# Second attention of a two-layer network: fp32 exponentials turned, halves taken out of PSUM by two engines, division on GpSimd, late weights split in pieces

## The chip, the cores and the metric

One Trainium2 chip, all 8 of its NeuronCores, one program in one launch. Each core computes half of the rows (128 of 256) of one of four sequences; the cores don't exchange data. The metric is the device time of the slowest core in microseconds. Engines are PE (TensorE), DVE (VectorE), ACT (ScalarE), POOL (GpSimd) and SP (which here only issues transfers).

## The reference

Two layers on x of shape (4, 256, 256). The change touches only the attention of the second layer and the splitting of weights of its feed-forward:

```python
# second attention: 16 heads, 4 key groups, head dimension 128; h = layernorm(x), ctx = context tokens
q, k, v = h @ wq, h @ wk, h @ wv            # k, v: 4 groups of 128
k_ctx, v_ctx = ctx @ wk_ctx, ctx @ wv_ctx
q, k, k_ctx = rms_norm(q), rms_norm(k), rms_norm(k_ctx)     # with weights
q, k = rope(q), rope(k)
K, V = concat(k_ctx, k), concat(v_ctx, v)   # 512 keys, each group serves 4 heads
scores = q @ K.T / sqrt(128) + mask         # causal on the last 256 keys
x = x + (softmax(scores) @ V) @ wo
# second feed-forward: base gate/up/down plus 8 experts of low rank (A, B), top 2 chosen
```

## The kernel before

Every large product is made in bf16 with its operands split into a high half (the value in bf16) and a low half (value minus high half, in bf16). A tile of fp32 words is a pair of bf16: the upper two bytes of a word are the high half, and `split_in_place` (L811, a subtraction of two SBUF inputs) writes the low half over the lower two. `TERMS` are the three products high·high, high·low, low·high.

`second_attention` has one instruction list for each engine, written out by hand, with semaphores between. Its four key groups u each have four heads h and four key tiles k of 128 keys (`NKT` = 4). For a group:

- PE `scores(u, h)`: three matmuls of 512 columns (L1200) and a mask matmul (L1201) into a PSUM bank of the head.
- DVE `maxima(u, s)` for head pair s: two reductions (L1082), then the bias as one product of two words a lane (L1084), which releases ACT.
- ACT `exps(u, h)` (L1006): the exponentials as fp32 words into `Pr`, with their sum.
- DVE `scale(u, s)`: reciprocal of the sums (L1089), two scalings by it in place (L1091); DVE `split(u, s)`: two splits (L811).
- PE `spread(u, k)` (L1215): for both halves x and four heads, eight bf16 transposes into one bank, waiting at k = 0 for all splits of the group (`s_lo`).
- ACT or DVE `out_of(u, k)` (L1014, L1103): one copy of 1024 bf16 words out of that bank; `BY_DVE` and `FETCHED` say which engine and with which count.
- PE `product(u, k)` (L1228): three matmuls into bank 6, over the four key tiles; ACT copies the result as high half (L1031), DVE `attended` takes the low half (L1108).
- PE `output(u)` (L1242): twelve matmuls into bank 7; after the last, DVE copies `XO` (L1135), which starts the second feed-forward.

PE's order for a group is spread 0 and 1, scores of heads 2 and 3 of the next group, product 0, spread 2, product 1, spread 3, scores of heads 0 and 1 two groups on, products 2 and 3, and the output of the group before. Seven warming matmuls (`keep_warm`, L85) stand ahead of the first group, ten ahead of the second.

POOL splits keys (`s_ktlo`) and queries, makes the last two groups' queries (`turn_queries`, L959, L961 and a split), splits the own tokens' values V between those two, and then splits the late weights in six instructions (`split_weights`): WB of the experts in two halves of 3584 columns, WD of 1792, WDA of 2048 and 1536, WDB of 1024. These weights are loaded during the attention and used by `second_ffn`, which waits for both halves of WB (`HAVE["WB1"]`) before its first experts and for WDA (`HAVE["WDA1"]`) at its third step.

Of the kernel before, what the change touches and what calls it, by code (L numbers as in the profile page):

```python
# [12 lines left out]
P = 128  # L13
# [106 lines left out]
LATE_PARTS = (("WB0", "WB", 0, 1), ("WB1", "WB", 1, 2), ("WD", "WD", 0, MT1), ("WDA0", "WDA", 0, 4), ("WDA1", "WDA", 4, MT1), ("WDB", "WDB", 0, ET1))  # L120


def setup(p):
# [40 lines left out]
    order = [n for n, _ in WEIGHTS] + [n for n, *_ in LATE_PARTS]  # L164
    p.HAVE = {n: i + 1 for i, n in enumerate(order)}
# [729 lines left out]
def second_attention(p):  # L895
# [3 lines left out]
    with ExitStack() as c:  # L899
# [13 lines left out]
        Pr = sb("Pr", [P, 2, REP1, NKT * P, 2], BF16)  # L913
# [27 lines left out]
        with nc.Block() as block:  # L941
# [5 lines left out]
            def _(g):  # L947
# [15 lines left out]

                queries(0)
# [3 lines left out]
                for t in range(TB):  # L968
                    g.wait_ge(s_vout, t + 1)
                    split_in_place(g, p.V[:, TB + t, :, :]).then_inc(s_vlo, 1)  # L970
                turn_queries(3)
                split_weights(p, g, "WB0 WB1 WD WDA0 WDA1 WDB")

            @block.scalar
            def _(act):
# [28 lines left out]
                def exps(u, h):  # L1004
                    act.wait_ge(s_nb, 2 * u + h // 2 + 1)
# [682 lines left out]
```

## Time and profile before

| what | us |
|---|---|
| median of 3 runs | 237.96 |
| range of the runs | 237.71 to 240.78 |
| span of the profiled execution, slowest core (core 1) | 236.9 |
| the median less that span, what lies around it | 1.0 |
| spans of the 8 cores | 229.8 to 236.9 |
| second attention's first maxima to `XO` copied, on core 1 | 116.66 to 186.71 |

The profile is one execution, read on its slowest core, and starts of instructions are counted from the start of that span. For the profiled execution no time of its own is listed beside the span; the lowest of the three runs is 0.8 above it. Matmuls are pipelined, so the length of a single one is longer than its share in a row of them; a timeline row gives the length of the whole row. Idle time of an engine that nobody waits for costs nothing.

### The profile page before, as it was taken

What the parts mean: (1) busy time and instruction counts of PE and PEld (TensorE: products, weight loads), DVE (VectorE), ACT (ScalarE), POOL (GpSimd) and SP (SyncE); (2) the same over time, 40 slices, a digit from 0 to 9 for tenths busy, and PEclk for the clock granted to TensorE, in tenths of its full rate; (3) what the DMA queues carried; (4) which work ended last, traced back from release to release, by engine and by line L of the source; (5) the groups of instructions that cost most, each with busy time, mean ns of one, the idle gap of its engine ahead of it and who ended that gap; (6) DMA issues with size and microseconds to landing.
All of it is one profiled execution on the core that took longest, in us unless ns stands there. A gap on an engine that the chain in (4) does not pass through costs nothing. (4 is left out here: it accounts for less than half of the span.)

```text
span 236.9 us, 3675 instructions; the slowest of 8 cores (229.8 to 236.9 us)
## 1 busy us (share of the span) xinstructions
PE 190.8 (81%) x1427; PEld 128.5 (54%) x1427; DVE 174.9 (74%) x320; ACT 98.4 (42%) x190; POOL 91.6 (39%) x77
## 2 busy tenths in 40 slices
PE   6398899978487796698990870469998899999995
PEld 2186566453345443397640530135755588988882
DVE  4668878659934868589899999996885476376664
ACT  2202799463250425134660342117494646332221
POOL 8991647899002003001889999920000000000000
PEclk9758999999967899999998597577999999999999
DMA  5899999800000000499910000000000000000000
GB/s 133 259 301 344 299 291 317 287 22 3 0 0 0 0 0 3 120 320 305 376 55 0 3 0 0 0 0 0 3 0 3 1 0 3 0 4 0 3 0 22
DMA packets 11607, 20.60 MB, mean 87 GB/s; under 512 B 1732, under 2 KB 7494, under 8 KB 11334
## 3 DMA queue, kind: packets, MB, share of 16 engines
q1 hardware_dynamic: 10374, 19.48, 25.8%
q10 hardware_dynamic: 928, 0.79, 1.3%
q0 software_dynamic: 288, 0.10, 0.4%
q8 instruction: 11, 0.18, 0.3%
q14 instruction: 6, 0.05, 0.1%
HBM read 20.33 MB, written 0.13 MB: 86 GB/s over the span
## 5 line engine op out<-in xcount | busy, mean ns | idle before, releaser
L811 POOL TENSOR_TENSOR kv_room<-kv_room 128x512 bf16<-128x512 f32 x8 | 9.1, 1155 | 48.7 <-DVE kv_room L1071 17.0
L1228 PE MATMUL c<-ropeT,kv_room 128*128 128x512 bf16 x48 | 13.1, 398 | 11.0 <-DVE ropeT L1103 10.5
L452 DVE TENSOR_REDUCE NM<-pair 128x2 bf16<-128x512 f32 (+1 forms) x24 | 15.8, 688 | 5.2 <-PE pair L567 3.1
L1014 ACT ACTIVATE ropeT<-c 128x1024 bf16<-128x1024 bf16 x12 | 11.9, 1025 | 18.6 <-PE c L1215 18.6
L1558 PE MATMUL d<-zm,WB 128*128 128x256 bf16 x168 | 19.3, 273 | 0.3 <-DVE zm L1434 0.3
L1558 PEld LDWEIGHTS d<-zm,WB 128*128 128x128 bf16 x168 | 16.3, 98 | 2.3 <-issue 0.5
L1215 PE MATMUL c<-identb,Pr 128*128 128x128 bf16 x128 | 9.8, 232 | 9.3 <-DVE Pr L811 9.3
L811 DVE TENSOR_TENSOR Pr<-Pr 128x512 bf16<-128x512 f32 x16 | 17.1, 1123 | 0.0
L1091 DVE TENSOR_SCALAR Pr<-Pr,rs 128x512 f32<-128x512 f32 x16 | 16.2, 1051 | 0.3
L1200 PE MATMUL c<-kv_room,QT 128*128 128x512 bf16 x48 | 15.4, 441 | 0.4 <-ACT Pr L1006 0.3
L1006 ACT ACTIVATE Pr<-c,bias,rq 128x512 f32<-128x512 f32 x16 | 12.3, 781 | 8.1 <-DVE bias L1084 8.1
L1215 PEld LDWEIGHTS c<-identb,Pr 128*128 128x128 bf16 x128 | 8.5, 104 | 12.2 <-DVE Pr L811 10.7
L1228 PEld LDWEIGHTS c<-ropeT,kv_room 128*128 128x128 bf16 x48 | 4.3, 101 | 16.1 <-DVE ropeT L1103 10.9
L811 POOL TENSOR_TENSOR WB<-WB 128x3584 bf16<-128x3584 f32 x2 | 12.7, 6383 | 0.0
L1082 DVE TENSOR_REDUCE nm<-c 128x1 f32<-128x512 f32 x16 | 10.5, 682 | 2.4 <-PE c L1201 2.2
L1084 DVE TENSOR_TENSOR bias<-nm,rq 128x2 f32<-128x2 f32 x8 | 11.8, 1472 | 0.3
L79 ACT ACT_TABLE_LOAD x8 | 10.3, 1283 | 3.6 <-issue 3.4
L1573 PE MATMUL d<-WQ,WDA 128*128 128x256 bf16 x84 | 10.3, 272 | 0.0
L85 PE MATMUL pair<-warm 128*128 128x512 bf16 x26 | 8.0, 466 | 1.3 <-POOL warm L281 1.3
L375 ACT ACTIVATE kv_room<-pair 128x512 f32<-128x512 f32 x15 | 8.0, 618 | 2.5 <-PE pair L591 2.5
L811 POOL TENSOR_TENSOR WQ<-WQ 128x4096 bf16<-128x4096 f32 x1 | 7.0, 7018 | 4.9 <-DMA WQ<-WQ_in 4.9
L1573 PEld LDWEIGHTS d<-WQ,WDA 128*128 128x128 bf16 x84 | 8.2, 98 | 1.0
(299 smaller groups left out, 487.2 us busy)
## 6 DMA issues: line engine op xcount, KB each, us to landing
WB<-WB_in SPq DMA_DIRECT2D x1, 3584.0 KB, 15.9
WQ<-WQ_in SPq DMA_DIRECT2D x1, 2048.0 KB, 16.4
WO<-WO_in SPq DMA_DIRECT2D x1, 2048.0 KB, 21.0
WG<-WG_in SPq DMA_DIRECT2D x1, 1792.0 KB, 15.6
WDA<-WDA_in SPq DMA_DIRECT2D x1, 1792.0 KB, 23.2
raw<-w12T_in SPq DMA_DIRECT2D x1, 1408.0 KB, 15.5
WA<-WA_in SPq DMA_DIRECT2D x1, 1024.0 KB, 23.5
WD<-WD_in SPq DMA_DIRECT2D x1, 896.0 KB, 19.1
```

The source lines that it names most:

```text
L452: v.tensor_reduce(out, src, AX.X, ALU.max, negate=True).then_inc(s_fa, 1)
L811: return g.tensor_tensor(half(words, 1), words_f32(words), half(words, 0), ALU.subtract)
L1006: act.activation(words_f32(Pr[:, u % 2, h, :, :]), Sb(h)[:, :], ACT.Exp, bias=bias[:, u % 2, h:h + 1], scale=rq[:, 1, REP1 * u + h:REP1 * ...
L1014: act.activation(PTs[:, i % 4, :, :], pairs(turned(u, k)), ACT.Copy).then_inc(s_ev, 1)
L1082: ch.add(v.tensor_reduce(nm[:, u % 2, h:h + 1], Sb(h)[:, :], AX.X, ALU.max, negate=True))
L1084: v.tensor_tensor(bias[:, u % 2, 2 * s:2 * s + 2], nm[:, u % 2, 2 * s:2 * s + 2], rq[:, 1, REP1 * u + 2 * s:REP1 * u + 2 * s + 2], ALU.mul ...
L1091: v.tensor_scalar(words_f32(Pr[:, u % 2, h, :, :]), words_f32(Pr[:, u % 2, h, :, :]), rs[:, u % 2, h:h + 1], None, ALU.mult).then_inc(s_p, 1)
L1200: pe.matmul(Sb(h)[:, :], half(QT[:, REP1 * u + h, :, :], x), half(p.KT[:, u, :, :], y), start=(i == 0), stop=False)
L1215: mm = pe.transpose(out[:, x * CH + h * P:x * CH + (h + 1) * P], half(Pr[:, u % 2, h, k * P:(k + 1) * P, :], x), p.identb[:, :])
L1228: mm = pe.matmul(bank[6][:, :], half(p.V[:, k, u * HD1:(u + 1) * HD1, :], y), PTs[:, i % 4, x, :], start=(k == 0 and n == 0), stop=(k == N ...
L1558: mm = pe.matmul(lora(m, w), half(p.WB[:, w, t, m * P:(m + 1) * P, :], x), zm[:, y, w, t, :], start=(i == 0), stop=(i == 3 * ET1 - 1))
L1573: mm = pe.matmul(ranks(t), half(p.WDA[:, m, t * P:(t + 1) * P, :], x), HW[:, y, m, :], start=(m == 0 and i == 0), stop=(m == MT1 - 1 and i ...
```

## The change

- The exponentials stay whole fp32 (`E` in place of `Pr`). DVE no longer scales or splits them: it makes the reciprocal of the sums (`inverse`) and POOL multiplies by it in place (`share`, one tensor_scalar of 128x512 a head).
- PE turns four fp32 tiles for a key tile (identity in fp32). ACT copies the high half out of PSUM (`high`), DVE subtracts it from the same bank for the low half (`low`). Products wait for `s_plo`.
- The bias is one tensor_scalar a head (`shift`), and ACT waits for each head's.
- DVE takes the low halves of V from PSUM (`value_lows`), which POOL did.
- POOL splits the late weights in 29 pieces (`LATE_PIECES`: 16 of WB of 448 columns, 4 of WD, 7 of WDA, 2 of WDB of 512), seven for each of the groups 1 to 3 between the divisions, the last eight behind them.
- PE's ten warming matmuls ahead of the second group go; `output(u-1)` stands ahead of the last product of its group, and the output of group 2 ahead of the last group's products.

The diff, cut:

```diff
-LATE_PARTS = (("WB0", "WB", 0, 1), ("WB1", "WB", 1, 2), ("WD", "WD", 0, MT1), ("WDA0", "WDA", 0, 4), ("WDA1", "WDA", 4, MT1), ("WDB", "WDB", 0, ET1))
+LATE_PIECES = ([("WB", w, t, n) for w in range(2) for t in range(ET1) for n in range(2)] + [("WD", m, min(m + 2, MT1)) for m in range(0, MT1, 2)]
+       + [("WDA", m, m + 1) for m in range(MT1)] + [("WDB", t, t + 2) for t in range(0, ET1, 2)])
...
-  part = {n: (w, i0, i1) for n, w, i0, i1 in LATE_PARTS}
...
-    w, i0, i1 = part.get(n, (n, 0, None))
-    g.wait_ge(p.loaded[w], 16)
-    split_in_place(g, p.weight[w][:, i0:i1]).then_inc(p.split_done, 1)
+    g.wait_ge(p.loaded[n], 16)
+    split_in_place(g, p.weight[n]).then_inc(p.split_done, 1)
+
+
+def split_late(p, g, pieces):
+
+  for name, *at in LATE_PIECES[pieces]:
+    g.wait_ge(p.loaded[name], 16)
+    if name == "WB":
+      w, t, n = at
+      words = p.WB[:, w, t, n * HID1 // 2:(n + 1) * HID1 // 2, :]
+    else:
+      words = p.weight[name][:, at[0]:at[1]]
+    split_in_place(g, words).then_inc(p.split_done, 1)
...
-    Pr = sb("Pr", [P, 2, REP1, NKT * P, 2], BF16)
+    E = sb("E", [P, 2, REP1, NKT * P])
...
-    turned = lambda u, k: bank[(4, 5, 4, 5)[k] if u < KV1 - 1 else (4, 5, 1, 2)[k]][:, :].bitcast(BF16)
-    pairs = lambda r: r.rearrange("p (x n) -> p x n", x=2)
-
-    BY_DVE = lambda u, k: (u, k) == (KV1 - 1, 1) or (k == 3 and u != KV1 - 2)
-    FETCHED = {(u, k): sum(BY_DVE(w, j) == BY_DVE(u, k) for w in range(KV1) for j in range(NKT) if (w, j) <= (u, k))
-         for u in range(KV1) for k in range(NKT)}
+    turned = lambda u, k: bank[(4, 5, 4, 5)[k] if u < KV1 - 1 else (4, 5, 1, 2)[k]]
...
+        def share(u, s):
+          g.wait_ge(s_sum, 2 * u + s + 1)
+          for h in (2 * s, 2 * s + 1):
+            g.tensor_scalar(E[:, u % 2, h, :], E[:, u % 2, h, :], rs[:, u % 2, h:h + 1], None, ALU.mult).then_inc(s_p, 1)
+
         queries(0)
...
         turn_queries(2)
-        for t in range(TB):
-          g.wait_ge(s_vout, t + 1)
-          split_in_place(g, p.V[:, TB + t, :, :]).then_inc(s_vlo, 1)
+        share(0, 0)
+        share(0, 1)
         turn_queries(3)
-        split_weights(p, g, "WB0 WB1 WD WDA0 WDA1 WDB")
+        done = 0
+        for u in range(1, KV1):
+          share(u, 0)
+          split_late(p, g, slice(done, done + 5))
+          share(u, 1)
+          split_late(p, g, slice(done + 5, done + 7))
+          done += 7
+        split_late(p, g, slice(done, None))
...
         def exps(u, h):
-          act.wait_ge(s_nb, 2 * u + h // 2 + 1)
-          act.activation(words_f32(Pr[:, u % 2, h, :, :]), Sb(h)[:, :], ACT.Exp, bias=bias[:, u % 2, h:h + 1],
+          act.wait_ge(s_nb, REP1 * u + h + 1)
+          act.activation(E[:, u % 2, h, :], Sb(h)[:, :], ACT.Exp, bias=bias[:, u % 2, h:h + 1],
                  scale=rq[:, 1, REP1 * u + h:REP1 * u + h + 1], accum_out=sm[:, u % 2, h:h + 1]).then_inc(s_e, 1)
-        def out_of(u, k):
+        def high(u, k):
           i = NKT * u + k
...
             act.wait_ge(s_pv, i - 3)
-          act.activation(PTs[:, i % 4, :, :], pairs(turned(u, k)), ACT.Copy).then_inc(s_ev, 1)
+          act.activation(PTs[:, i % 4, 0, :], turned(u, k)[:, :], ACT.Copy).then_inc(s_phi, 1)
...
           values(s)
+        exps(1, 0)
+        exps(1, 1)
         for u in range(KV1):
-          for s in range(2):
-            for k in (2 * s, 2 * s + 1):
-              if not BY_DVE(u, k) and (u, k) != (KV1 - 2, 3):
-                out_of(u, k)
-            if u + 1 < KV1:
-              exps(u + 1, 2 * s)
-              exps(u + 1, 2 * s + 1)
-          if u == KV1 - 2:
-            out_of(u, 3)
+          for k in range(NKT):
+            high(u, k)
+          if u + 1 < KV1:
+            exps(u + 1, 2)
+            exps(u + 1, 3)
+          if u + 2 < KV1:
+            exps(u + 2, 0)
+            exps(u + 2, 1)
           act.wait_ge(s_pv, NKT * (u + 1))
...
-        def maxima(u, s):
+        def peak(u, h):
+          v.wait_ge(s_s, REP1 * u + h + 1)
+          ch.add(v.tensor_reduce(nm[:, u % 2, h:h + 1], Sb(h)[:, :], AX.X, ALU.max, negate=True))
+
+        def shift(u, s):
+          ch.wait()
           for h in (2 * s, 2 * s + 1):
-            v.wait_ge(s_s, REP1 * u + h + 1)
-            ch.add(v.tensor_reduce(nm[:, u % 2, h:h + 1], Sb(h)[:, :], AX.X, ALU.max, negate=True))
-          ch.wait()
-          v.tensor_tensor(bias[:, u % 2, 2 * s:2 * s + 2], nm[:, u % 2, 2 * s:2 * s + 2],
-                  rq[:, 1, REP1 * u + 2 * s:REP1 * u + 2 * s + 2], ALU.mult).then_inc(s_nb, 1)
-
-        def scale(u, s):
+            v.tensor_scalar(bias[:, u % 2, h:h + 1], nm[:, u % 2, h:h + 1], rq[:, 1, REP1 * u + h:REP1 * u + h + 1], None, ALU.mult).then_inc(s_nb, 1)
+
+        def inverse(u, s):
           v.wait_ge(s_e, REP1 * u + 2 * s + 2)
-          ch.link(v.reciprocal(rs[:, u % 2, 2 * s:2 * s + 2], sm[:, u % 2, 2 * s:2 * s + 2]))
-          for h in (2 * s, 2 * s + 1):
-            v.tensor_scalar(words_f32(Pr[:, u % 2, h, :, :]), words_f32(Pr[:, u % 2, h, :, :]), rs[:, u % 2, h:h + 1], None, ALU.mult).then_inc(s_p, 1)
-
-        def split(u, s):
-          for h in (2 * s, 2 * s + 1):
-            v.wait_ge(s_p, REP1 * u + h + 1)
-            split_in_place(v, Pr[:, u % 2, h, :, :]).then_inc(s_lo, 1)
-
-        def out_of(u, k):
+          v.reciprocal(rs[:, u % 2, 2 * s:2 * s + 2], sm[:, u % 2, 2 * s:2 * s + 2]).then_inc(s_sum, 1)
+
+        def low(u, k):
           i = NKT * u + k
-          v.wait_ge(s_kT, i + 1)
-          if i >= 4:
-            v.wait_ge(s_pv, i - 3)
-          v.tensor_copy(PTs[:, i % 4, :, :], pairs(turned(u, k))).then_inc(s_evd, 1)
+          v.wait_ge(s_phi, i + 1)
+          v.tensor_tensor(PTs[:, i % 4, 1, :], turned(u, k)[:, :], PTs[:, i % 4, 0, :], ALU.subtract).then_inc(s_plo, 1)
+
+        def value_lows(t):
+          v.wait_ge(s_vout, t + 1)
+          words = p.V[:, TB + t, :, :]
+          v.tensor_tensor(half(words, 1), bank[4 + t][:, :], half(words, 0), ALU.subtract).then_inc(s_vlo, 1)
...
         v.wait_ge(s_rq, 1)
-        maxima(0, 0)
-        maxima(0, 1)
         for i in range(2):
-          scale(0, i)
-          split(0, i)
-        maxima(1, 0)
+          peak(0, 2 * i)
+          peak(0, 2 * i + 1)
+          shift(0, i)
+        inverse(0, 0)
+        value_lows(0)
+        inverse(0, 1)
+        value_lows(1)
+        peak(1, 0)
+        peak(1, 1)
+        shift(1, 0)
         for u in range(KV1):
+          low(u, 0)
+          low(u, 1)
           if u + 1 < KV1:
-            maxima(u + 1, 1)
-            scale(u + 1, 0)
-            if BY_DVE(u, 3):
-              out_of(u, 3)
-            split(u + 1, 0)
-            scale(u + 1, 1)
-            split(u + 1, 1)
-            if u + 2 < KV1:
-              maxima(u + 2, 0)
-          else:
-            out_of(u, 1)
-            out_of(u, 3)
+            peak(u + 1, 2)
+            peak(u + 1, 3)
+            shift(u + 1, 1)
+            inverse(u + 1, 0)
+          low(u, 2)
+          low(u, 3)
+          if u + 2 < KV1:
+            peak(u + 2, 0)
+          if u + 1 < KV1:
+            inverse(u + 1, 1)
+          if u + 2 < KV1:
+            peak(u + 2, 1)
+            shift(u + 2, 0)
           attended(u)
...
           if k == 0:
-            pe.wait_ge(s_lo, REP1 * u + REP1)
+            pe.wait_ge(s_p, REP1 * (u + 1))
             if u == 0:
-              pe.wait_ge(s_vout, TB)
-          last = (u, k - 2) if k >= 2 else (u - 1, k + 2)
+              pe.wait_ge(s_vlo, TB)
           if i >= 2 and (u < KV1 - 1 or k < 2):
-            pe.wait_ge(s_evd if BY_DVE(*last) else s_ev, FETCHED[last])
-          out = turned(u, k)
-          for x in range(2):
-            for h in range(REP1):
-              mm = pe.transpose(out[:, x * CH + h * P:x * CH + (h + 1) * P], half(Pr[:, u % 2, h, k * P:(k + 1) * P, :], x), p.identb[:, :])
+            pe.wait_ge(s_plo, i - 1)
+          for h in range(REP1):
+            mm = pe.transpose(turned(u, k)[:, h * P:(h + 1) * P], E[:, u % 2, h, k * P:(k + 1) * P], p.identf[:, :])
           mm.then_inc(s_kT, 1)
...
             pe.wait_ge(s_olo, u)
-          pe.wait_ge(s_evd if BY_DVE(u, k) else s_ev, FETCHED[u, k])
+          pe.wait_ge(s_plo, i + 1)
           if u == 0 and k == 0:
             pe.wait_ge(p.ctx_sems["vlo"], TB)
-            pe.wait_ge(s_vlo, TB)
             pe.wait_ge(s_xq, 1)
...
         for u in range(KV1 - 1):
-          if u == 1:
-            keep_warm(p, pe, bank[7][:, :], 10)
           spread(u, 0)
...
           product(u, 2)
-          if u == KV1 - 2:
+          if u >= 1:
             output(u - 1)
           product(u, 3)
-          if 1 <= u < KV1 - 2:
-            output(u - 1)
         for k in range(NKT):
           spread(KV1 - 1, k)
+        output(KV1 - 2)
         for k in range(NKT):
           product(KV1 - 1, k)
-        output(KV1 - 2)
         output(KV1 - 1)
```

## Rows read from the trace of the kernel before

**Rows 1.** the page's first line: span of the slowest core

```profile
span 236.9 us, 3675 instructions; the slowest of 8 cores (229.8 to 236.9 us)
```

**Rows 2.** busy us and count of each engine by stretch, then granted clock, DMA share, GB/s

```profile
131.30:158.30 27.00, 14.33 (x70) 6.82 (x70) 26.86 (x19) 6.71 (x12) 24.22 (x6) 0.74 0.00 1
158.30:169.70 11.40, 11.33 (x76) 6.92 (x77) 9.26 (x21) 6.60 (x12) 0.00 (x0) 0.85 0.00 1
169.70:178.70 9.00, 7.87 (x66) 4.75 (x64) 7.45 (x16) 7.39 (x13) 0.00 (x0) 1.00 0.00 0
178.70:187.00 8.30, 7.47 (x68) 5.12 (x68) 3.19 (x5) 4.04 (x6) 0.00 (x0) 1.00 0.01 2
```

**Rows 3.** timeline of PE: start us, length us, line, instruction [idle before <-releaser]

```profile
97.23 0.66 PE L1143 MATMUL c<-identf,xn 128*128 128x128 f32 x4
...
122.27 0.84 PE L1200 MATMUL c<-kv_room,QT 128*128 128x512 bf16 x3
...
131.41 1.89 PE L1215 MATMUL c<-identb,Pr 128*128 128x128 bf16 x16 [6.69 <-DVE Pr L811]
...
136.80 0.81 PE L1228 MATMUL c<-ropeT,kv_room 128*128 128x512 bf16 x3
...
160.84 1.49 PE L1200 MATMUL c<-kv_room,QT 128*128 128x512 bf16 x3
...
168.39 1.52 PE L1242 MATMUL c<-WO,room 128*128 128x256 bf16 x12
169.75 1.05 PE L1215 MATMUL c<-identb,Pr 128*128 128x128 bf16 x16
```

**Rows 4.** timeline of POOL

```profile
53.02 6.17 POOL L811 TENSOR_TENSOR WG<-WG 128x3584 bf16<-128x3584 f32 x1
...
116.86 2.53 POOL L959 TENSOR_TENSOR QX<-QX,ropeQ 128x512 f32<-128x512 f32 x2
...
121.83 1.23 POOL L811 TENSOR_TENSOR kv_room<-kv_room 128x512 bf16<-128x512 f32 x1
...
124.81 3.11 POOL L959 TENSOR_TENSOR QX<-QX,ropeQ 128x512 f32<-128x512 f32 x2
...
130.73 12.73 POOL L811 TENSOR_TENSOR WB<-WB 128x3584 bf16<-128x3584 f32 x2
```

**Rows 5.** timeline of DVE

```profile
54.45 4.76 DVE L480 TENSOR_SCALAR mean<-mean 128x3 f32<-128x3 f32 x1
...
113.65 1.41 DVE L939 TENSOR_TENSOR ropeT<-c,ropeQ 64x512 f32<-64x512 f32 x2
...
116.66 1.43 DVE L1082 TENSOR_REDUCE nm<-c 128x1 f32<-128x512 f32 x2
118.12 1.29 DVE L1084 TENSOR_TENSOR bias<-nm,rq 128x2 f32<-128x2 f32 x1
...
132.56 4.80 DVE L1084 TENSOR_TENSOR bias<-nm,rq 128x2 f32<-128x2 f32 x1
...
143.58 7.03 DVE L1091 TENSOR_SCALAR Pr<-Pr,rs 128x512 f32<-128x512 f32 x2
...
186.29 0.42 DVE L1135 COPY XO<-c 128x256 f32<-128x256 f32 x1 [1.63 <-PE c L1242]
```

**Rows 6.** groups by line and shape, POOL and DVE: count | busy us, mean ns | idle

```profile
L811 POOL TENSOR_TENSOR kv_room<-kv_room 128x512 bf16<-128x512 f32 x8 | 9.1, 1155 | 48.7 <-DVE kv_room L1071 17.0 <-POOLq L258 16.2 <-DVE kv_room L882 14.8
...
L961 POOL TENSOR_TENSOR QT<-QX 128x512 f32<-128x512 f32 x2 | 2.6, 1302 | 0.2
...
L322 POOL CAST CTS<-CT 128x512 bf16<-128x512 f32 x1 | 0.6, 599 | 0.0
...
L1108 DVE TENSOR_TENSOR room<-c,room 128x512 bf16<-128x512 f32 x4 | 2.8, 688 | 2.6 <-ACT room L1031 2.6
```

**Rows 7.** timeline of ACT

```profile
122.20 0.79 ACT L1006 ACTIVATE Pr<-c,bias,rq 128x512 f32<-128x512 f32 x1
...
178.12 0.60 ACT L1031 ACTIVATE room<-c 128x512 bf16<-128x512 f32 x1 [0.91 <-PE c L1228]
```

More of the change, by code:

```diff
@@ L163, in setup @@
     p.split_done, p.out_stored = p.sems(p.top, "split_done out_stored")
-    order = [n for n, _ in WEIGHTS] + [n for n, *_ in LATE_PARTS]
-    p.HAVE = {n: i + 1 for i, n in enumerate(order)}
+    p.HAVE = {n: i + 1 for i, n in enumerate([n for n, _ in WEIGHTS] + [n for n, *_ in LATE_PIECES])}
     kinds = "v vout vlo k sq ms rms inv diag rep rs kt ktlo".split()
@@ L916, in second_attention @@
         (s_var, s_sd, s_xn, s_dch, s_tr, s_hhi, s_hlo, s_tab, s_kp, s_ksq, s_kms, s_krms, s_kinv, s_kdiag, s_krep, s_krot, s_kt, s_ktlo, s_v, s_vout, s_vlo, s_lo,
-         s_qp, s_qsq, s_qss, s_qrms, s_rq, s_qt, s_qtlo, s_xq, s_late, s_s, s_nb, s_e, s_p, s_kT, s_ev, s_evd, s_pv, s_ohi, s_olo, s_y) = \
+         s_qp, s_qsq, s_qss, s_qrms, s_rq, s_qt, s_qtlo, s_xq, s_late, s_s, s_nb, s_e, s_sum, s_p, s_kT, s_phi, s_plo, s_pv, s_ohi, s_olo, s_y) = \
             p.sems(c, "var6 sd6 xn6 dch6 tr6 hhi6 hlo6 tab6 kp6 ksq6 kms6 krms6 kinv6 kdiag6 krep6 krot6 kt6 ktlo6 v6 vout6 vlo6 lo6 "
-                      "qp6 qsq6 qss6 qrms6 rq6 qt6 qtlo6 xq6 late6 s6 nb6 e6 p6 kT6 ev6 evd6 pv6 ohi6 olo6 y6")
+                      "qp6 qsq6 qss6 qrms6 rq6 qt6 qtlo6 xq6 late6 s6 nb6 e6 sum6 p6 kT6 phi6 plo6 pv6 ohi6 olo6 y6")
         UPD = [(x, w, k) for x, w in TERMS for k in range(KD)]
@@ L1545, in shares @@
                     mm.then_inc(s_wp, 1)
-                pe.wait_ge(p.split_done, p.HAVE["WB1"])
+                pe.wait_ge(p.split_done, p.HAVE["WB"])
                 def experts(m):
@@ L1585, in _ @@
                         pe.wait_ge(s_bev, MT1)
-                        pe.wait_ge(p.split_done, p.HAVE["WDA1"])
+                        pe.wait_ge(p.split_done, p.HAVE["WDA"])
                     if m >= 2:
```

## Prediction

> **What bounds the kernel now.** I began with the page's first line: the slowest core's span is 236.9 us [rows 1]. The time is 237.96 us in the median of three, 1.0 us above that span; I take this 1.0 us as what lies around the span, and since the span belongs to one execution, my sum is made on the span and 1.0 is added again. A measurement of this kernel can tell about 2% from no change, 4.8 us.
>
> Next the windows over the second attention, cut where PE begins to turn the exponentials of each of the four key groups [rows 2]. The first stretch is 27.0 us long, the next two 11.4 and 9.0, though the work of a group is the same each time. In the long one DVE is busy for 26.86 of 27.00 us and POOL for 24.22, while PE is busy for 14.33; in the others POOL is idle. So the time is lost while POOL works, and DVE is the engine that looks full.
>
> The DVE timeline shows how [rows 5]. The product of two words a lane (L1084) takes 4.80 us at 132.56 and ends at 137.4; two scalings (L1091) take 7.03 us. On POOL the two halves of WB are split from 130.73 in 12.73 us, 6.4 us each [rows 4]: the first ends at 137.1, where that DVE product ends. A tensor_scalar on three words a lane, L480, runs from 54.45 for 4.76 us to 59.21, and POOL's split of WG from 53.02 to 59.19 [rows 4, 5]. So a DVE instruction with two SBUF inputs, or a tensor_scalar within SBUF, stands until the POOL instruction under way has ended. A DVE instruction that reads PSUM doesn't: L939 takes 1.41 us for two at 113.65, and two maxima (L1082) 1.43 at 116.66 although POOL works at L959 from 116.86 [rows 4, 5]. DVE isn't full of work, it waits behind POOL's long splits. PE waits in turn: at 131.41 it had been idle for 6.69 us for DVE's L811 [rows 3].
>
> The Trainium skill says the same of the port pair that the two engines share ("SBUF — State Buffer", section on the two separate sides: whichever starts first has the pair for the whole instruction). It also says ("VectorE: DVE Perf Modes", Mode 2×_2P) that a one-source instruction takes both ports only where the outermost dimension that isn't one is even or equal; a tensor_scalar on one word a lane, as the change's `shift` is, has no such dimension and would not be held. Rows show three words held and none with one; if one word isn't held, the sum below is shorter by 0.6 us.
>
> **The change, part by part.** *The exponentials' path.* DVE loses per group four scalings and four splits: 0.88 and 1.35 us a pair without POOL, far more with it. It gains four subtractions out of PSUM (`low`); L1108 has that form and takes 0.69 us [rows 6], with a following one 0.6 later. The bf16 pair copies of 1024 words become 512-word copies of 0.60 us on ACT as L1031 [rows 7]. PE turns four fp32 tiles for a key tile where it turned eight bf16: four fp32 (L1143) take 0.66 us, sixteen bf16 1.05, so eight 0.6 [rows 3]. I take 0.43 us a key tile in a row of them at full clock for either: no change.
>
> *The division on POOL* (`share`). POOL has never run it in this trace. Bounds for one of 128x512: the cast L322, one input, 0.60 us; L961, two inputs, 1.30 [rows 6]. It has one tensor input like the cast, so I take the value near it, 0.65. (The Trainium skill, "GPSIMD Engine Reference", Engine selection, advises VectorE for elementwise work but calls one-input instructions on GpSimd roughly line-rate. By its factor of 2 for two inputs the sum would be the rival at 1.3.)
>
> *The late weights.* A piece of WB is 448 columns; 512 columns take 1.155 us in the mean of eight, some beside DVE [rows 6], and 3584 take 6.37 [rows 4], 0.80 for 448 by proportion. I take 0.92 for a piece, five 4.6, bounds 0.80 and 1.15. These pieces are now interleaved: two divisions, five pieces, two divisions, two pieces for each group from the second. PE can't turn a group until its last division, so the pieces that were beside the path now stand on it. What they buy is that no DVE instruction is held for over some 1.3 us.
>
> *Forward pass, on the slowest core's clock.* Until POOL begins the split of V at 121.83 nothing differs [rows 4]. That split goes to DVE (two of 0.69, reading PSUM), which is waiting for ACT there. The first two exponentials are done by then; POOL divides them 121.85 to 123.15. The fourth starts at 122.20 and lasts 0.79 [rows 7], with its sum and the inverse 123.4; POOL divides to 124.7. PE turns from 124.75 instead of 131.41. POOL then turns queries until 130.3 at the latest (3.11 us as at 124.81 [rows 4], then 1.30 and 1.16 [rows 6]). Meanwhile DVE has the maxima of the next group by 125.6; `shift` may stand twice behind POOL, to 127.2; exponentials to 128.2, high halves (0.60, then 0.5) to 129.3, low to 130.1, two maxima to 131.35, shift and inverse to about 131.4. Not held, it would be 131.1 or less.
>
> From there POOL sets the pace. From that inverse to the turning of the group: 2 × 0.65 + 4.6 + 2 × 0.65 = 7.2 us. From the turning of a group to the first inverse of the next, with PE at full clock: copy 0.6 after 0.6 of turning, first low 1.9, second 2.5, two maxima 3.75, shift and inverse 4.2; scores of two heads (0.79 each, from L1200's 0.84 for three of the four) are done before their maxima. POOL has two pieces in that time and idles for over 2 us, so this shift is not held. The other shift (of heads 0 and 1, two groups on) may be held for up to 2 us, and is covered by POOL's five pieces, during which nothing else needs it.
>
> PE idles about 4.6 us before the second group and 2 before the later ones. After 6.69 us idle it turned sixteen tiles in 1.89 us instead of 1.05 [rows 3], and the stretch of 158.3 to 169.7 had a granted clock of 0.85 with L1200 at 1.49 us instead of 0.84 [rows 2, 3]. At 1.2 GHz the second step's turnings and scores take 4.7 us, and the step 5.8. I take 5.8 for it, 4.8 for the next, and 0.5 more at the end.
>
> Last group: turning 1.72, the output of group 2 (1.52 for twelve at L1242, 1.33 in a row), four products (0.81, then 0.65) end at 5.8; copy 0.60, low 0.69, output 1.45, XO copy 0.42, with the gaps between them 9.1 us. Before it was 8.0 from 178.7, since the output of group 2 stood behind the products and covered the copy and low.
>
> Sum: 131.4 + 3 × 7.2 + 5.8 + 4.8 + 9.1 + 0.5 = 173.2, where XO is copied at 186.29 + 0.42 = 186.7 now [rows 5]. Gain 13.5 us. What follows (50.2 us of the last feed-forward) is unchanged. POOL finishes its last eight pieces of about 1.04 at some 174, ahead of where the last part's PE needs WDA; WB's sixteen pieces are done in group 3. Covered if that holds; if WDA were late, each piece would cost its 1.04. Span 223.4, time 224.5.
>
> **Rivals.** *A: a division costs what a two-input instruction does.* Every 0.1 us costs 3 × 4 × 0.1 + 0.2 = 1.4 us. At 1.0 the gain is 8.6 (229.4), at 1.3 it is 4.4 (233.6). For it: every tensor_tensor of that size on POOL is at 1.15 to 1.3 [rows 6]. Against: the cast.
>
> *B: POOL is cheaper or PE stays at full clock.* With division 0.60, pieces of 0.80, no clock loss and no held shift: 131.1 + 3 × 6.4 + 2 × 4.2 + 9.1 = 167.8, gain 18.9, 219.1. For it: no idle stretch of PE is as long as the 6.69 us of now. Against: 4.6 us ahead of the second group remains.
>
> *C, slower than before: PE stays at 1.2 GHz through the whole attention.* The change takes away ten warming matmuls and leaves PE idle in each group. PE's work from 124.75 at full clock is some 31.5 us (turning 16 × 0.43, scores 10 × 0.79, products 16 × 0.65, outputs 4 × 1.33 and 0.9 for the residual); at 1.2 GHz 63 us with nothing overlapped, ending at 187.8 beside 186.7, so 239.0. It decides only when PE at half clock has more work in a group (about 17 us) than POOL's step plus DVE's (11.4). For it: 0.74 in the first stretch. Against: 1.00 in two others with short gaps [rows 2]. The Trainium skill ("TensorE: Matmul & The Clock Gate", PE-mode transpose) says that turnings don't count as activity like matmuls; here the scores and products stand between them.
>
> *D, slower too: POOL is held by DVE at its divisions*, and each takes 1.8 us: gain −2.6, 240.6. Then the change would only have moved the holding from one engine to the other. From 1.6 us on it is slower than before. For it: L959 at 124.81 took 3.11 instead of 2.53 with DVE scaling beside it [rows 4]. Against: after the change DVE's large instructions read PSUM.
>
> **How the numbers follow.** Forecast (219.5 to 227.5) 0.62; A 0.20 (half of it beyond 231); B 0.08; C 0.05; D 0.05. The best case is 219.1 and A at 1.1 is 230.8: the range 219.5 to 231.0 leaves out a tenth for the rest of A, C and D, and a little of B. Faster by over 2% (under 233.2): forecast, B and nearly all of A, 0.89; within 2%: the rest of A and most of C, 0.07; slower by over 2% 0.04 (part of C and D).
>
> **What would show it.** In the profile after: first turning at about 124.8, and the next about 14, 12 and 12 us apart; 16 POOL divisions of 0.6 to 0.7 us, each last pair right before PE's turning and named as its releaser; pieces of 0.85 to 1.0; no DVE instruction over 2 us in the attention; XO copied at about 173. Wrong if divisions take over 1 us, if PE's releaser at a turning is DVE, or if the clock stays at half in most of the attention.

## The result

The changed kernel is slower: 242.76 us in the median of four (242.23 to 244.19) against 237.84 for the kernel before, ratio 1.0255 with the 95% interval [1.0204, 1.0306]. Forecast was 224.5, with a range of 219.5 to 231.0. The slowest core's span is 240.9 us in the profiled execution [rows 1 has 236.9]. Any kernel here has some executions that are one or two per cent slower, with one die's cores at a lower clock; ratios with their intervals are taken between executions that are not, against runs of the kernel before made beside each experiment, while medians are of all executions.

The quantity on which the rest hangs is the stretch from the first maxima (L1082, after L1098) to the end of the `XO` copy, which can be read on every core; below it is called the stretch. It doesn't carry the scatter of the cores' starts, nor what comes behind it. Behind it lie 50.1 to 50.5 us to the end of the span on every core of every kernel here, except in e1 and e10. The stretches are:

| kernel | stretch, us, lowest to highest of 8 cores |
|---|---|
| before | 68.4 to 70.1 |
| changed | 71.5 to 73.6 |
| forecast for the changed | 56.5 |

From the page and the groups by shape of the changed kernel, the line that answers to [rows 1], POOL's divisions, and the DVE group in the place of the 4.80 us of [rows 5]:

```profile
span 240.9 us, 3557 instructions; the slowest of 8 cores (233.5 to 240.9 us)
...
L972 POOL TENSOR_SCALAR E<-E,rs 128x512 f32<-128x512 f32 x16 | 24.8, 1561 | 9.5 <-DVE rs L1107 9.5
...
L1103 DVE TENSOR_SCALAR bias<-nm,rq 128x1 f32<-128x1 f32 x16 | 2.7, 209 | 0.3
```

A division takes 1.56 us, not 0.65, and 1.56 is above the upper bound of 1.30 that the prediction set. No bias instruction is held: 0.34 us for two. POOL's timeline over groups 0 to 3 (the groups are counted from 0), and PE's (start, length, line, instruction, idle before and its releaser):

```profile
122.59 6.19 POOL L972 TENSOR_SCALAR E<-E,rs 128x512 f32<-128x512 f32 x4
...
134.40 3.10 POOL L972 TENSOR_SCALAR E<-E,rs 128x512 f32<-128x512 f32 x2 [0.68 <-DVE rs L1107]
137.47 4.50 POOL L821 TENSOR_TENSOR WB<-WB 128x448 bf16<-128x448 f32 x5
141.94 3.10 POOL L972 TENSOR_SCALAR E<-E,rs 128x512 f32<-128x512 f32 x2
145.01 1.83 POOL L821 TENSOR_TENSOR WB<-WB 128x448 bf16<-128x448 f32 x2
151.22 3.11 POOL L972 TENSOR_SCALAR E<-E,rs 128x512 f32<-128x512 f32 x2 [4.38 <-DVE rs L1107]
...
168.15 3.10 POOL L972 TENSOR_SCALAR E<-E,rs 128x512 f32<-128x512 f32 x2 [4.49 <-DVE rs L1107]
...
176.00 3.10 POOL L972 TENSOR_SCALAR E<-E,rs 128x512 f32<-128x512 f32 x2
```

```profile
128.83 1.63 PE L1234 MATMUL c<-identf,E 128*128 128x128 f32 x8 [3.38 <-POOL E L972]
...
145.10 1.97 PE L1234 MATMUL c<-identf,E 128*128 128x128 f32 x8 [6.93 <-POOL E L972]
146.86 1.49 PE L1222 MATMUL c<-kv_room,QT 128*128 128x512 bf16 x3
...
161.92 1.97 PE L1234 MATMUL c<-identf,E 128*128 128x128 f32 x8 [4.70 <-POOL E L972]
...
179.16 3.67 PE L1234 MATMUL c<-identf,E 128*128 128x128 f32 x16 [6.94 <-POOL E L972]
...
188.73 1.53 PE L1260 MATMUL c<-WO,room 128*128 128x256 bf16 x12 [1.42 <-DVE room L1122]
```

The reader is to see one chain. The first inverse of group 1 releases POOL at 134.40; two divisions (3.10), five pieces (4.50), two divisions (3.10) end at 145.04, and PE turns the group at 145.10, after 6.93 us idle, released by POOL's E L972. The inverse of group 2 releases POOL at 151.22. Every turning waits for POOL, and POOL then stands idle for 4.4 us waiting for DVE. The windows, cut at the turnings (busy time of PE, PEld, DVE, ACT, POOL, then granted clock), against [rows 2]:

```profile
128.80:145.10 16.30, 9.34 (x45) 5.26 (x45) 6.93 (x15) 6.02 (x13) 15.46 (x14) 0.83 0.00 1
145.10:161.90 16.80, 12.12 (x60) 7.59 (x60) 6.93 (x15) 6.13 (x13) 12.42 (x12) 0.80 0.00 0
161.90:179.20 17.30, 10.01 (x49) 6.08 (x49) 5.42 (x11) 4.50 (x9) 12.81 (x12) 0.80 0.00 1
179.20:190.80 11.60, 9.65 (x52) 6.97 (x52) 3.88 (x6) 4.47 (x7) 9.47 (x10) 0.80 0.00 0
```

The long stretch of 27.0 us is gone, but the short ones of 11.4, 9.0 and 8.3 have become 16.8, 17.3 and 11.6. DVE's busy time fell from 26.86 to 6.9, as meant; the loss moved to POOL's list. The granted clock is 0.80 to 0.83 in them, which is full and half speed mixed: L1222 takes 1.49 us at 146.86, as L1200 does at 160.84 in [rows 3], and the granted clock there was 0.50 (1.2 GHz) from 145.2 to 146.8 us.

### The profile page after: what moved, and what is told of

It is laid out like the page before. It is cut to its first block and busy times, and to the rows that moved or that the text cites. A ratio compares the mean times of both kernels' runs of the same rounds, so it can differ in the third digit from the quotient of the medians.

```text
span 240.9 us, 3557 instructions; the slowest of 8 cores (233.5 to 240.9 us)
## 1 busy us (share of the span) xinstructions
PE 191.8 (80%) x1353; PEld 130.9 (54%) x1353; DVE 145.5 (60%) x310; ACT 96.7 (40%) x194; POOL 115.0 (48%) x114
## 5 line engine op out<-in xcount | busy, mean ns | idle before, releaser
L1234 PE MATMUL c<-identf,E 128*128 128x128 f32 x64 | 12.9, 364 | 22.0 <-POOL E L972 22.0
L821 POOL TENSOR_TENSOR kv_room<-kv_room 128x512 bf16<-128x512 f32 x6 | 6.7, 1134 | 48.8 <-POOLq L268 17.1
L972 POOL TENSOR_SCALAR E<-E,rs 128x512 f32<-128x512 f32 x16 | 24.8, 1561 | 9.5 <-DVE rs L1107 9.5
L1112 DVE TENSOR_TENSOR ropeT<-c,ropeT 128x512 bf16<-128x512 f32 x16 | 11.1, 692 | 26.3 <-ACT ropeT L1030 26.3
L1234 PEld LDWEIGHTS c<-identf,E 128*128 128x128 f32 x64 | 10.7, 189 | 25.1 <-POOL E L972 23.9
L1030 ACT ACTIVATE ropeT<-c 128x512 bf16<-128x512 f32 x16 | 9.6, 598 | 33.4 <-PE c L1234 33.4
L1222 PE MATMUL c<-kv_room,QT 128*128 128x512 bf16 x48 | 16.7, 471 | 0.1
L821 POOL TENSOR_TENSOR WB<-WB 128x448 bf16<-128x448 f32 x16 | 14.5, 938 | 0.0
L1022 ACT ACTIVATE E<-c,bias,rq 128x512 f32<-128x512 f32 x16 | 12.3, 777 | 4.9 <-DVE bias L1103 4.9
L1246 PE MATMUL c<-ropeT,kv_room 128*128 128x512 bf16 x48 | 12.4, 380 | 0.3 <-DVE ropeT L1112 0.3
L1098 DVE TENSOR_REDUCE nm<-c 128x1 f32<-128x512 f32 x16 | 10.8, 685 | 2.4 <-PE c L1223 2.3
L821 POOL TENSOR_TENSOR WO<-WO 128x4096 bf16<-128x4096 f32 x1 | 7.0, 7018 | 3.9 <-DMA WO<-WO_in 3.9
L1122 DVE TENSOR_TENSOR room<-c,room 128x512 bf16<-128x512 f32 x4 | 2.8, 692 | 9.8 <-ACT room L1048 9.8
```

The costliest lines, as they stand in the source:

```text
L821: return g.tensor_tensor(half(words, 1), words_f32(words), half(words, 0), ALU.subtract)
L972: g.tensor_scalar(E[:, u % 2, h, :], E[:, u % 2, h, :], rs[:, u % 2, h:h + 1], None, ALU.mult).then_inc(s_p, 1)
L1022: act.activation(E[:, u % 2, h, :], Sb(h)[:, :], ACT.Exp, bias=bias[:, u % 2, h:h + 1], scale=rq[:, 1, REP1 * u + h:REP1 * u + h + 1], acc ...
L1098: ch.add(v.tensor_reduce(nm[:, u % 2, h:h + 1], Sb(h)[:, :], AX.X, ALU.max, negate=True))
L1112: v.tensor_tensor(PTs[:, i % 4, 1, :], turned(u, k)[:, :], PTs[:, i % 4, 0, :], ALU.subtract).then_inc(s_plo, 1)
L1222: pe.matmul(Sb(h)[:, :], half(QT[:, REP1 * u + h, :, :], x), half(p.KT[:, u, :, :], y), start=(i == 0), stop=False)
```

## The experiments

Theory P: POOL's list sets the pace, through the division's price and through the pieces that stand between the divisions. Rivals: K, PE's clock and idleness cost the time whatever POOL does; and that fp32 turning, the halves taken out of PSUM, or the later output order costs it. The stretches below are lowest to highest of the 8 cores.

**e1: divisions together, pieces behind.**

```diff
-                    share(u, 0)
-                    split_late(p, g, slice(done, done + 5))
-                    share(u, 1)
-                    split_late(p, g, slice(done + 5, done + 7))
+                    share(u, 0)
+                    share(u, 1)
+                    split_late(p, g, slice(done, done + 7))
```

> The changed kernel with POOL's four divisions of a group together and the seven pieces of late weights behind them. Theory P (POOL's serial list sets the pace: 1.55 us for a division, 4.5 us of pieces between the pairs): a group is turned 4.3 us earlier, three times, so the attention ends about 13 us earlier and the time is 229 to 231 us. Rival K (the time is lost to PE's clock and to PE's idleness, whatever POOL's order): less than 3 us of change.

Stretch 57.6 to 59.3 us, 14 less than the changed kernel's; time 233.14 (10 runs), ratio to before 0.991 [0.9865, 0.9957]. POOL's timeline shows the four divisions of groups 2 and 3 in one row and the idle gap gone:

```profile
139.22 3.10 POOL L972 TENSOR_SCALAR E<-E,rs 128x512 f32<-128x512 f32 x2 [0.24 <-DVE rs L1106]
142.28 6.29 POOL L821 TENSOR_TENSOR WB<-WB 128x448 bf16<-128x448 f32 x7
148.54 6.18 POOL L972 TENSOR_SCALAR E<-E,rs 128x512 f32<-128x512 f32 x4
154.69 6.28 POOL L821 TENSOR_TENSOR WB<-WB 128x448 bf16<-128x448 f32 x7
160.94 6.18 POOL L972 TENSOR_SCALAR E<-E,rs 128x512 f32<-128x512 f32 x4
```

Groups are turned 12.4 us apart instead of 16.8, and the expected 13 us came in the stretch. POOL now has no idle time from 139.2 on: 12.4 us is what its four divisions and seven pieces take, so the list's length sets the pace, no longer the wait for DVE.

The median is only 9.6 us below the changed kernel's. The rest was lost behind the stretch, where 55.0 to 57.7 us follow instead of 50.2. First this kernel on its slowest core, then the changed one:

```profile
177.71 0.42 DVE L1156 COPY XO<-c 128x256 f32<-128x256 f32 x1 [1.63 <-PE c L1259]
179.42 2.04 POOL L821 TENSOR_TENSOR WDB<-WDB 128x512 bf16<-128x512 f32 x2
181.80 0.43 DVE L1409 BATCH_NORM_STATS2 stD<-XO 128x6 f32<-128x256 f32 x1 [3.67 <-PEq L946]
```

```profile
191.05 0.43 DVE L1410 BATCH_NORM_STATS2 stD<-XO 128x6 f32<-128x256 f32 x1 [0.32 <-PEq L946]
```

`XO` is copied at 178.13, but the last feed-forward (L1409) starts at 181.80, 0.34 us after POOL's last piece has ended (181.46). L946 opens the block that holds all engines' lists of the second attention, and the next block begins when the last of them is through, POOL's too. In the changed kernel POOL was through 2.06 us ahead of `XO` (188.67 against 190.73), so nothing showed. Here this wait costs 3.3 us on seven of the cores and 5.0 on one, and PE, which idled meanwhile, then runs at half clock for a while (0.51 granted from 181.9 to 184.7 us), another 1.5 to 4 us.

**e2: warming matmuls in PE's gaps.**

```diff
+                    if u == 1:
+                        keep_warm(p, pe, bank[7][:, :], 30)
+                    elif u == 2:
+                        pe.wait_ge(s_olo, u)
+                        keep_warm(p, pe, bank[6][:, :], 14)
                     spread(u, 0)
...
+                pe.wait_ge(s_olo, KV1 - 1)
+                keep_warm(p, pe, bank[6][:, :], 24)
```

> The changed kernel with warming matmuls in PE's idle stretches before groups 1, 2 and 3 (30, 14 and 24 of 512 columns). Theory K (clock): the step from the turning of a group to the next group's first inverse falls from 6.1 us to about 4.3, twice, and the last group's turning from 3.7 to 1.9 us: 5 to 6 us, so 237 us; three turnings still wait for POOL. Theory P alone, with the clock of no weight: no change beyond 1 us.

Stretch 66.7 to 67.5 us, 6 less, as theory K expected; time 237.65, ratio 0.9955 [0.99, 1.0011]. With the gap filled, PE turns eight tiles in 1.09 us instead of 1.97 and the granted clock is 1.00 in the windows from the second group on:

```profile
127.70:144.00 16.30, 15.81 (x74) 8.20 (x75) 6.93 (x15) 6.02 (x13) 15.45 (x14) 0.90 0.00 1
144.00:159.00 15.00, 13.12 (x74) 7.67 (x74) 6.65 (x15) 6.03 (x13) 12.39 (x12) 1.00 0.00 0
159.00:174.40 15.40, 13.02 (x72) 7.07 (x72) 5.13 (x11) 4.40 (x9) 12.79 (x12) 1.00 0.00 1
174.40:184.00 9.60, 7.45 (x52) 5.09 (x52) 3.60 (x6) 4.15 (x7) 9.52 (x10) 1.00 0.00 0
```

Turnings are 15.0 and 15.4 us apart and each still names POOL as its releaser. So from the second group on the clock cost the changed kernel 6 us; the first group's turning still ran at a low clock here (1.65 us for eight tiles). It is a consequence: the clock falls where PE waits for POOL.

**e3: the kernel before with the late weights in 29 pieces in a row**, nothing else changed.

```diff
-                split_weights(p, g, "WB0 WB1 WD WDA0 WDA1 WDB")
+                split_late(p, g, slice(0, None))
```

> The kernel before, with only the late weights in 29 pieces, in a row, where the six splits stood. If DVE's holding behind POOL's long splits was what cost it its time (19.5 us in ten held instructions), each is now held for at most 0.95 us: 8 to 12 us gained, 226 to 230 us. Rival: the port goes back and forth, every DVE and POOL instruction waits for the other, and POOL's list gets longer: no more than 3 us gained.

Stretch 64.8 to 66.4 us, 4 less than before; time 235.27 (11 runs), ratio 0.989 [0.9832, 0.9954]. The rows that answer to [rows 5]:

```profile
129.19 0.47 DVE L1094 TENSOR_TENSOR bias<-nm,rq 128x2 f32<-128x2 f32 x1
...
133.27 0.84 DVE L1094 TENSOR_TENSOR bias<-nm,rq 128x2 f32<-128x2 f32 x1
...
134.22 2.12 DVE L1101 TENSOR_SCALAR Pr<-Pr,rs 128x512 f32<-128x512 f32 x2
...
136.86 2.23 DVE L821 TENSOR_TENSOR Pr<-Pr 128x512 bf16<-128x512 f32 x2
```

The bias falls from 4.80 to 0.47 and 0.84 us, a pair of scalings from 7.03 to 2.12. But a pair that takes 0.88 alone still takes 2.0 to 2.3, as it would if each of the two waits for the piece under way; POOL pays too, 17.30 us for the sixteen pieces of WB in its timeline, where e4 takes 14.30. The mechanism of holding is right, its share was over-estimated: 4 us where 8 to 12 were expected.

**e4: the division on ACT**, POOL left with the pieces, the second inverse one place earlier on DVE.

```diff
-                        g.tensor_scalar(E[:, u % 2, h, :], E[:, u % 2, h, :], rs[:, u % 2, h:h + 1], None, ALU.mult).then_inc(s_p, 1)
+                        act.activation(E[:, u % 2, h, :], E[:, u % 2, h, :], ACT.Copy, scale=rs[:, u % 2, h:h + 1]).then_inc(s_p, 1)
...
                     if u + 1 < KV1:
                         exps(u + 1, 2)
                         exps(u + 1, 3)
+                        share(u + 1, 0)
+                        share(u + 1, 1)
```

> The changed kernel with the sixteen divisions on ACT (copy scaled by a word a lane) and POOL left with the pieces alone. Theory P: a division at 0.55 to 0.6 us leaves the path with about 2.3 us in place of 10.7 per group, groups turned every 10.6 us instead of 16.8: 216 to 221 us. Rival: ACT becomes the bound (its load is some 8.5 us a group) or fp32 turning itself costs: over 226 us.

Stretch 48.6 us on every core; time 217.72, ratio 0.918 [0.9115, 0.9253]. The sixteen divisions are busy 10.2 us on ACT, 0.64 each in a row of four, and PE's turnings come 9.7 to 10.7 us apart at full clock:

```profile
129.14 1.09 PE L1229 MATMUL c<-identf,E 128*128 128x128 f32 x8 [0.69 <-ACT E L1014]
...
138.87 1.09 PE L1229 MATMUL c<-identf,E 128*128 128x128 f32 x8 [1.78 <-ACT E L1014]
...
149.54 1.04 PE L1229 MATMUL c<-identf,E 128*128 128x128 f32 x8
...
159.65 1.97 PE L1229 MATMUL c<-identf,E 128*128 128x128 f32 x16 [1.41 <-ACT E L1014]
```

With the same fp32 turning, the same halves out of PSUM and the same pieces the kernel is 8% faster than before. That rules out turning and halves as the cause, and the output order too, which is the changed kernel's here. This edit takes both the price and the place of the divisions out of POOL's list; e1 and e6 part the two.

**e5: forms of the division, one for each group**. Groups 1 and 3 leave the division out (a constant factor, a plain copy), so this run gives prices of instructions and no time to compare.

```diff
+                        if u == 0:
+                            g.tensor_tensor(row, row, word.broadcast_to([P, NKT * P]), ALU.mult).then_inc(s_p, 1)
+                        elif u == 1:
+                            g.tensor_scalar(row, row, 0.01, None, ALU.mult).then_inc(s_p, 1)
+                        elif u == 2:
+                            for i in range(2):
+                                last = g.tensor_scalar(row[:, i * 256:(i + 1) * 256], row[:, i * 256:(i + 1) * 256], word, None, ALU.mult)
+                            last.then_inc(s_p, 1)
+                        else:
+                            g.tensor_copy(row, row).then_inc(s_p, 1)
```

> The changed kernel with POOL's division in another form in each group, to price the forms: group 0 a tensor_tensor with the word repeated along the row, group 1 a tensor_scalar by a constant (the division left out, times 0.01), group 2 the same division in two halves of 256 columns a head, group 3 a plain copy in place (the division left out). If the word read from SBUF makes the 1.55 us, the constant takes about 0.6 to 0.7; if it is the tensor_scalar itself, the constant takes 1.5 too and a half about 0.8. The tensor_tensor should take 1.3 and the copy 0.6.

```profile
L979 POOL TENSOR_SCALAR E<-E,rs 128x256 f32<-128x256 f32 x8 | 7.2, 922 | 4.3 <-DVE rs L1117 4.3
...
L976 POOL TENSOR_SCALAR E<-E 128x512 f32<-128x512 f32 x4 | 5.9, 1484 | 0.0
...
L974 POOL TENSOR_TENSOR E<-E,rs 128x512 f32<-128x512 f32 x4 | 4.0, 1038 | 0.0
...
L982 POOL COPY E<-E 128x512 f32<-128x512 f32 x4 | 2.3, 613 | 3.9 <-DVE rs L1117 3.9
```

The word isn't the cause: a constant takes 1.48 us. From 256 to 512 columns the price goes from 0.92 to 1.56 (the changed kernel's L972), 2.5 ns a column. The two-input form, expected at 1.3, takes 1.04, a third less than the one-input form that does the same; only the copy is at the 0.6 from which the prediction had taken its price. Why the one-input form costs more than the two-input one, no run shows.

**e6: all divisions as tensor_tensor on POOL.**

```diff
-                        g.tensor_scalar(E[:, u % 2, h, :], E[:, u % 2, h, :], rs[:, u % 2, h:h + 1], None, ALU.mult).then_inc(s_p, 1)
+                        g.tensor_tensor(E[:, u % 2, h, :], E[:, u % 2, h, :], rs[:, u % 2, h:h + 1].broadcast_to([P, NKT * P]), ALU.mult).then_inc(s_p, 1)
```

> The changed kernel with all sixteen divisions as tensor_tensor with the word repeated along the row. If it takes 1.28 us as the two-input rows of its size, 14 divisions on the path save 0.28 each: the attention's stretch falls by 3.9 us from 73.3 to 69.4 us, time 238 to 239. Rival (the price of a division is covered by something else): no change.

Stretch 60.5 to 62.7 us, 11 less than the changed kernel's where 3.9 had been expected; time 230.90, ratio 0.970 [0.9612, 0.9792]. Fourteen divisions at 0.52 less are 7.3 us. The other 4 I put down to PE's clock, since the gaps shrink; no run takes this part by itself:

```profile
127.31 1.09 PE L1234 MATMUL c<-identf,E 128*128 128x128 f32 x8 [1.20 <-POOL E L972]
...
140.69 1.97 PE L1234 MATMUL c<-identf,E 128*128 128x128 f32 x8 [5.68 <-POOL E L972]
...
154.49 1.09 PE L1234 MATMUL c<-identf,E 128*128 128x128 f32 x8 [2.53 <-POOL E L972]
...
167.68 3.49 PE L1234 MATMUL c<-identf,E 128*128 128x128 f32 x16 [5.19 <-POOL E L972]
```

At 127.31 and 154.49, after 1.20 and 2.53 us idle, eight tiles take 1.09; at 140.69, after 5.68, they take 1.97. One form of one instruction decides here between slower and faster than before.

**e7: the division on DVE**, pieces on POOL, the second inverse one place earlier as in e4.

```diff
+                    v.wait_ge(s_sum, 2 * u + s + 1)
+                    for h in (2 * s, 2 * s + 1):
+                        v.tensor_scalar(E[:, u % 2, h, :], E[:, u % 2, h, :], rs[:, u % 2, h:h + 1], None, ALU.mult).then_inc(s_p, 1)
```

> The changed kernel with the sixteen divisions on DVE (tensor_scalar of 512 words, 0.49 us when not held) and POOL left with the pieces. Theory H (a DVE instruction within SBUF is held until the piece under way ends): each takes 0.5 to 1.3 us while POOL works, DVE's list grows by some 3 us a group and then 2; stretch 52 to 56 us, more than the 48.6 us of the division on ACT. Without holding: 47 to 49 us.

```profile
131.13 1.75 DVE L1096 TENSOR_SCALAR E<-E,rs 128x512 f32<-128x512 f32 x2
...
147.37 2.19 DVE L1096 TENSOR_SCALAR E<-E,rs 128x512 f32<-128x512 f32 x2
...
156.75 0.88 DVE L1096 TENSOR_SCALAR E<-E,rs 128x512 f32<-128x512 f32 x2
```

A pair takes 1.75 to 2.19 us beside the pieces and 0.88 once POOL is through; stretch 53.7 to 55.8, time 224.43, ratio 0.947 [0.9351, 0.9579]. Theory H holds: 5 to 7 us more than on ACT.

**e8: e4 with the output of group 2 behind the last products**, as before the change.

```diff
-                output(KV1 - 2)
                 for k in range(NKT):
                     product(KV1 - 1, k)
+                output(KV1 - 2)
```

> The division on ACT as in e4_divide_act, and the output of group 2 behind the last group's products as in the kernel before, so that it covers the last copy and low half. PE waited 1.42 us for DVE there: the stretch falls from 48.6 by 1.3 to 47.3 us. Rival: PE then waits for the first low half of the last group instead, and nothing is gained.

Stretch 47.6 us on all cores, 1.0 less; part of the rival holds too, as the timeline shows PE waiting 0.41 us for the first low half at 162.99. Time 216.45 in the median of four (214.05 to 220.87) against 238.52 of before beside it; there is no interval for its ratio. It is well below both kernels and has the shortest stretch of all versions; that it beats e4 by 1.0 us is seen in the stretch alone, as the executions of the two overlap in time.

**e9: the bias as a product of two one-word inputs.**

```diff
-                        v.tensor_scalar(bias[:, u % 2, h:h + 1], nm[:, u % 2, h:h + 1], rq[:, 1, REP1 * u + h:REP1 * u + h + 1], None, ALU.mult).then_inc(s_nb, 1)
+                        v.tensor_tensor(bias[:, u % 2, h:h + 1], nm[:, u % 2, h:h + 1], rq[:, 1, REP1 * u + h:REP1 * u + h + 1], ALU.mult).then_inc(s_nb, 1)
```

> The changed kernel with the bias of a head as a tensor_tensor of one word a lane (two SBUF inputs) in place of the tensor_scalar of one word. In the changed kernel these pairs took 0.34 us, unheld, though POOL was busy. If two SBUF inputs are what is held, the pair behind the first group (POOL at divisions) and the pairs of heads 0 and 1 two groups on (POOL at pieces) take 1 to 3 us each, and no other DVE instruction changes; the stretch hardly moves (under 1 us), as these stand beside POOL's list. If nothing is held, one word is too little for any conflict.

```profile
120.34 1.35 DVE L1103 TENSOR_TENSOR bias<-nm,rq 128x1 f32<-128x1 f32 x2
...
127.76 0.23 DVE L1103 TENSOR_TENSOR bias<-nm,rq 128x1 f32<-128x1 f32 x2
...
139.76 1.82 DVE L1103 TENSOR_TENSOR bias<-nm,rq 128x1 f32<-128x1 f32 x2
```

Held for 1.35 us beside POOL's queries and 1.82 beside its pieces; but at 127.76, with POOL at its divisions (one SBUF input and a word), 0.23, where 1 to 3 had been expected; it is the same on all 8 cores. Stretch 72.1 to 73.3, unchanged. One word a lane in a tensor_scalar isn't held, in a product it is, beside POOL instructions with two inputs.

**e10: e1 and e6 together.**

```diff
                     share(u, 0)
-                    split_late(p, g, slice(done, done + 5))
                     share(u, 1)
-                    split_late(p, g, slice(done + 5, done + 7))
+                    split_late(p, g, slice(done, done + 7))
...
+                        g.tensor_tensor(E[:, u % 2, h, :], E[:, u % 2, h, :], rs[:, u % 2, h:h + 1].broadcast_to([P, NKT * P]), ALU.mult).then_inc(s_p, 1)
```

> The changed kernel with both repairs of POOL's list: divisions as tensor_tensor (1.04 us measured in the run before) and a group's four together with the seven pieces behind. A group is then turned about 10.7 us after the one before (the second inverse of the next group comes 8.6 us after a turning, two divisions more), the stretch 51 us, time 219 to 221 us. If PE's clock falls again in the gaps, 1 to 2 us a group more: 55 us.

Stretch 48.4 to 50.1 us, turnings 9.4, 10.2 and 10.2 us apart, nearly as good as the division on ACT, and about as expected. The time, 225.30 (ratio 0.958 [0.9549, 0.9616]), is 4 us above what was expected from it. The 4 us and more lie behind the stretch, as in e1: 57.4 to 58.8 us instead of 50.2. On the slowest core `XO` is copied at 164.51, POOL's last piece ends at 167.80, and PE begins the last feed-forward at 168.15, at half clock (0.54 granted from 168.2 to 178.5 us):

```profile
168.15 0.56 PE L1501 MATMUL d<-wealth,ones 1*128 1x8 f32 x2 [4.10 <-PEq L946]
...
174.19 4.54 PE L1520 MATMUL d<-hTd,WA 128*128 128x128 bf16 x48
```

The 48 matmuls of L1520 took 2.84 us in e1 on its slowest core. Elsewhere POOL is through before `XO`, but for 0.2 us in e2; with the division on ACT it is through long before (157.36, `XO` at 168.97). That accounts for most of the 7.6 us by which e4 beats e10 in time, where the stretch gives 1.5.

## Why the prediction was wrong

- *What bounded the kernel before.* Right: DVE was held behind POOL's long splits (4.80 and 7.03 us became 0.47 to 0.84 and 2.12 in e3). With that cut alone the gain was 4 us of stretch, for holding stayed in smaller portions.
- *The chain after.* Right in its order: first inverse, two divisions, five pieces, two divisions, turning, and "from there POOL sets the pace" (PE's four turnings all name POOL).
- *The division at 0.65 us: the step that failed.* It measured 1.56, over the 1 us that the prediction names as a sign of being wrong. The bounds were taken from a cast and from a two-input product and 1.56 lies above both: the prediction took for a bound what was a row of another operation. On the slowest core the stretch was 73.3 us instead of 56.5 (173.2 less 116.7). Of the 16.8, 2.2 came ahead of the first inverse of group 1 (four divisions, partly covered); 11.1 between the first inverse and the turning, three times (10.8, 10.8 and 11.1 us instead of 7.2), of which the two pairs of divisions make 10.8. The Trainium skill ("GPSIMD Engine Reference", Engine selection) calls one-input instructions roughly line-rate; the copy agrees (0.61), the tensor_scalar doesn't (1.56), and it is the two-input product, which the page ranks lower, that is faster here (1.04).
- *The clock.* Taken too small by 3.5 us, the rest of the 16.8: the two steps from turning to inverse took 6.1 each (5.8 and 4.8 forecast) and the end 11.6 (9.6 forecast). Longer divisions made longer gaps. e2 priced the loss from the second group on at 6 us.
- *Pieces.* 0.94 for 0.92, five in 4.50 for 4.6: right for WB; the three of WD among group 3's five took 3.04, 0.3 more than three of WB.
- *shift.* Not held: 0.33 us for two at 155.09, beside POOL's pieces. The trace agrees with what the prediction drew from the Trainium skill ("VectorE: DVE Perf Modes", Mode 2×_2P).
- *Rivals.* A named the mechanism, but stopped at 1.3 us; its own slope, 1.4 us for each 0.1, gives 237.2 at 1.56, and the clock is most of the rest. C and D, the two beyond the old time, didn't happen as told: the clock was 0.80 to 0.83, not 0.5, and POOL wasn't held by DVE (every pair of divisions took 3.10 or 3.11 us, and four 6.19, whatever DVE did). D's break-even of 1.6 us was next to what a division took, for another reason, and with the clock's loss the point lay lower: e6 at 1.04 is faster than before, the change at 1.56 slower.
- *The order of POOL's list.* The prediction noted that the pieces "now stand on" the path and did not weigh that they need not: e1 took 14 us out of the stretch without touching any price, though 5 to 7 of them came back behind it.
- *The last pieces.* The prediction held them covered until PE needs WDA, and the text ahead of it has the copy of `XO` start the last feed-forward. In e1 and e10 the feed-forward began 0.34 us after POOL's whole list had ended, 3.3 us or more after `XO`. The changed kernel didn't show it (POOL through 2.06 us ahead of `XO`), but the forecast's own figures, POOL through at 174 and `XO` at 173.2, would have added about 0.8 us (an estimate).

## What to carry to other kernels

Price an instruction on the engine that is to run it in the very form it will have; a row of another operation of that size is no bound, and where a whole chain hangs on it, its unknown price belongs into the range with a wide end. On an in-order engine, work that nobody waits for yet goes behind all that somebody waits for, not between its halves; but where a stage ends only when every engine's list has ended, somebody waits for the end of that list too, and its whole length is to be summed beside the critical path. When two engines hold each other, look for a third that isn't held (here ACT, 0.64 us a division) before cutting the work into pieces.

## What the runs showed of the hardware

- POOL, 128x512 fp32 in place: copy 0.61 us, product of two inputs (one of them a repeated word) 1.04, tensor_scalar by a constant 1.48, by a word 1.56; two halves of 256 columns 0.92 each.
- ACT does the same product in 0.64 us in a row and wasn't held: four took 2.55 or 2.56 us each time, beside POOL's pieces and without them. DVE takes 0.44 alone and 0.9 to 1.1 beside POOL.
- DVE against POOL: a tensor_scalar of three words a lane was held for 4.76 us [rows 5], one of one word a lane never in the changed kernel (sixteen, 0.21 us in the mean); products of one word a lane were held up to 1.83 us for two beside POOL instructions with two inputs (e9), and not beside POOL's tensor_scalars (0.23).
- PE's clock: after 1.20 and 2.53 us idle in e6 eight fp32 tiles were turned in 1.09 us (granted clock 1.00, 2.4 GHz), after 4.70 and 6.93 in the changed kernel in 1.97 (0.50, 1.2 GHz). The last gap doesn't tell it alone: sixteen tiles took 3.43 us after 2.23 us idle in e10 (0.54 granted) and 1.97 after 1.41 in e4 (1.00).
